# Two heads' state matmuls moved ahead of the scores in a chunked retention kernel

## The diff under test

In `retention_phase` the state matmuls of heads 0 and 1 (four matmuls, into PC) are issued before the scores of head 0, no longer behind the scores of head 7. Nothing else is changed.

```diff
+        for h in range(2):
+            kv_mms(h)
         for h in range(HH):
             scores(h)
             sevac(h)
-        for h in range(4):
+        for h in range(2, 4):
             kv_mms(h)
         for h in range(HH):
             inner(h)
```

## The program it belongs to

```python
qkv = hidden_states @ W_qkv                     # 1024 -> 1024 q, 1024 k, 2048 v
q = _apply_rotary(q, sin, cos, scale); k = _apply_rotary(k, sin, cos, 1.0 / scale)
retention = jnp.einsum('bhtd,bhsd->bhts', q, k) * dk ** (-0.5)
retention = retention * decay_mask[None]        # decay ** (n - m), causal
out = jnp.einsum('bhts,bhsv->bhtv', retention, v)
normed = ((g - mu) * jax.lax.rsqrt(var + GN_EPS)).reshape(b, t, V_DIM)
proj_out = jax.nn.silu(hidden_states @ W_g) * normed @ W_proj
# x = x + proj_out(layernorm(x)); then x = x + ffn(layernorm(x)), one expert per sequence
```

## The kernel as it stood

| quantity | value |
|---|---|
| time, median of 2 runs | 3064.07 us (3040.42 and 3087.73) |
| profiled execution, its own time | 3041.01 us |
| its span, slowest core (cores 2999.5 to 3039.4) | 3039.4 us |
| TensorE matmul busy | 1649.9 us (54%) |
| VectorE busy | 1229.6 us (40%) |
| ScalarE busy | 647.5 us (21%) |
| mean granted TensorE clock, core 0 | 0.731 |
| chain that ended last | PE 35%, DVE 19%, ACT 16%, DMA 16%, issue 10% |
| idle of TensorE ended by the projection's weights (L769 from DMA wp) | 116.2 us |

### One profiled run, no edit

The page is one execution under the profiler, slowest core; times in us unless marked ns, Lnnn a source line. Parts: engine busy times, 40 slices in busy tenths (PEclk is TensorE's granted clock), DMA queues, the critical chain, the costliest instruction groups (busy, mean ns, idle before and its releaser), DMA issues.

```text
span 3039.4 us, 28960 instructions; the slowest of 8 cores (2999.5 to 3039.4 us)
## 1 busy us (share of the span) xinstructions
PE 1649.9 (54%) x8174; PEld 838.0 (28%) x8174; DVE 1229.6 (40%) x2293; ACT 647.5 (21%) x1196; POOL 206.5 (7%) x336
## 2 busy tenths in 40 slices
PE   0056565565656656566556565656656655633232
PEld 0022232323232323233232323232323323322121
DVE  1013426262616263543526262616253353533433
ACT  0013222221222222222222222222222222221000
POOL 0100000000000000000000000000000000000100
PEclk6577777686877777777778686877777777866555
DMA  8883253545453534435354545453544534423575
GB/s 140 114 219 112 98 192 118 180 145 180 142 184 111 171 127 162 164 118 176 109 180 131 180 146 180 139 174 110 159 152 118 183 102 166 147 96 104 160 254 201
DMA packets 156945, 459.23 MB, mean 151 GB/s; under 512 B 14197, under 2 KB 26486, under 8 KB 146294
## 3 DMA queue, kind: packets, MB, share of 16 engines
q1 hardware_dynamic: 110262, 277.02, 29.7%
q0 software_dynamic: 37312, 113.26, 13.7%
q10 hardware_dynamic: 9216, 67.11, 5.9%
HBM read 432.17 MB, written 58.72 MB: 162 GB/s over the span
## 4 chain that ended last, share of the span: by engine, by line
PE 35%; DVE 19%; ACT 16%; DMA 16%; issue 10%; POOL 2%; DVEq 1%; ACTq 1%; POOLq 0%; SPq 0%; another core or an unknown queue 0%
DMA wp<-wproj_bf 7%; PE PA L572 6%; DMA wqkvg_bf<-wqkvg 4%; PE PA L769 4%; PE PA L506 4%; PE PC L382 4%; PE PB L506 4%; PE PB L769 3%; PE PC L572 3%; DMA outT<-out_sb 3%; ACT v_sb L582 3%; PE PD L572 2%; DVE gst L707 2%; POOL xp_sb L783 2%; DVE gst L704 2%
## 5 line engine op out<-in xcount | busy, mean ns | idle before, releaser
L371 DVE TENSOR_TENSOR ao_sb<-qs_sb 128x1024 bf16<-128x1024 bf16 x64 | 44.3, 692 | 792.8 <-ACT qs_sb L368 792.8
L572 PE MATMUL PA<-wnb,lnx_sb 128*128 128x512 bf16 x1024 | 337.6, 414 | 49.7 <-ACT v_sb L582 27.8
L572 PE MATMUL PC<-wnb,lnx_sb 128*128 128x512 bf16 x512 | 213.1, 416 | 238.0 <-ACT v_sb L582 212.4
L769 PE MATMUL PA<-ggT_sb,wp 128*128 128x256 bf16 x1024 | 245.1, 329 | 141.9 <-DMA wp<-wproj_bf 116.2
L769 PE MATMUL PB<-ggT_sb,wp 128*128 128x256 bf16 x1024 | 245.6, 330 | 23.9 <-ACT pe_sc L780 23.9
L506 PE MATMUL PA<-wnb,lnx_sb 128*128 128x512 bf16 x512 | 166.3, 407 | 160.2 <-DMA wnb<-wqkvg_bf 145.1
L572 PE MATMUL PD<-wnb,lnx_sb 128*128 128x512 bf16 x512 | 211.2, 412 | 14.6 <-ACT v_sb L582 6.5
L769 PEld LDWEIGHTS PA<-ggT_sb,wp 128*128 128x128 bf16 x1024 | 110.0, 116 | 205.1 <-issue 176.7
L506 PE MATMUL PB<-wnb,lnx_sb 128*128 128x512 bf16 x512 | 163.6, 403 | 3.1 <-ACT qbf L517 3.0
L453 POOL DMA_DIRECT2D wnb<-wqkvg_bf x128 | 69.5, 543 | 1345.7 <-PE PB L506 883.7
L572 PEld LDWEIGHTS PA<-wnb,lnx_sb 128*128 128x128 bf16 x1024 | 101.6, 103 | 198.5 <-issue 107.3
(11 more groups left out here) (216 smaller groups left out, 2669.9 us busy)
## 6 DMA issues: line engine op xcount, KB each, us to landing
wnb<-wqkvg_bf SPq DMA_DIRECT2D x256, 512.0 KB, 6.3
wp<-wproj_bf SPq DMA_DIRECT2D x256, 512.0 KB, 6.5
wnb<-wqkvg_bf POOLq DMA_DIRECT2D x128, 512.0 KB, 5.1
x<-xt ACTq DMA_DIRECT2D x16, 1024.0 KB, 5.0
tab<-tabs ACTq DMA_DIRECT2D x16, 1024.0 KB, 8.0
xp<-xp_sb ACTq DMA_DIRECT2D x16, 1024.0 KB, 9.3
x<-xp POOLq DMA_DIRECT2D x16, 1024.0 KB, 8.7
outT<-out_sb ACTq DMA_DIRECT2D x16, 1024.0 KB, 4.8
```

The lines of the kernel that those rows point to most:

```text
L572: S.op("tensor", lambda E, m=m, k=k, P=P, wb=wb: E.matmul(P, lnx_sb[:, k, m * 128:(m + 1) * 128], wb[:, k % 4, :], start=(k == 0), stop=(k ...
L769: S.op("tensor", lambda E, vtp=vtp, sub=sub, vt=vt, f=f, P=P, fo=fo: E.matmul(P[:, fo:fo + C], wp_sb[vtp % 4][:, sub, f * 128:(f + 1) * 12 ...
```

## Forecast, written ahead of the run

The prediction took a VectorE-ScalarE ladder to bound each chunk where the change acts; a later first mask multiply, 15 x 1.45 = 22 us, added to the profiled 3041 us made 3062 us, range 3036 to 3090.

## On the chip

New time over old: 1.0067, so slower.

The changed kernel takes 3061.03 us (median of 37 runs). The kernel before, which had only two timed runs when the prediction was made, has 3041.42 us over 35 runs. Some runs of an eight-core program fall into a slower state, as the one of 3087.73 us did; medians here are over all runs, ratios over the others alone. The ratio is 1.0067, 95% interval [1.005, 1.0085]: slower by 0.67%, about 20 us. The stated 3064.07 us, the median of 3040.42 and 3087.73, lay above what the kernel before usually takes.

What follows compares the result with a forecast made beforehand.

Steps and rivals of the forecast that it cites:

- the ladder of VectorE and ScalarE: In the retention: alternating VectorE and ScalarE steps, not TensorE, set the pace from first mask multiply to inner matmuls.
- cost nothing at their old place: Behind the scores of head 7: state matmuls lie inside the ladder, so taking two heads out gives back nothing.
- hold the scores until VectorE's late copy of PC is done: Ahead of head 0's scores: TensorE, in order, waits until 1399.24 us, then passes four matmuls in 0.85 us.
- the base of the sum: Whole kernel: 22 us were added to the profiled execution's 3041 us (faster timed run 3040.42 us), giving 3062 us.
- The size of the wait: At the retention's first mask multiply: start 1.4 to 1.5 us later, 15 x 1.45 = 22 us in all.
- The prediction's way to a clearly slower result: Inner matmuls: later clock rise, some 25 at 0.21 not 0.11 us, 43 us more, 3105 us; over 2% slower 0.04.
- The rival of a faster result: Old place: the two heads' 0.85 us would lie on the path, 14 us at best, 3027 us; over 2% faster 0.01.

## Afterwards

### Why the prediction had the mechanism right and the comparison wrong

**The mechanism.** The prediction said that the stretch is bounded by the ladder of VectorE and ScalarE, that the state matmuls cost nothing at their old place, and that at the new place they make TensorE hold the scores until VectorE's late copy of PC is done. The trace and the runs bear out each part, with 0.7 us in sixteen chunks as the cost at the old place. The main cause of the 0.67% is this: the moved state matmuls of heads 0 and 1 write PC (a PSUM tensor), VectorE's copy of PC from the chunk before ends only just before the retention's first mask multiply, and TensorE issues in order, so the scores that the mask multiply needs come behind the copy and behind four matmuls. VectorE waits 1.59 us for them, 15 times, 23.8 us in the trace of the changed kernel on core 0, where the kernel before has none of these waits. With the copy of PC (and the matmul that fills PC for it) moved ahead of VectorE's last operation of the normalisation, and the state matmuls left where the change put them, the waits are down to one of 1.6 us and the ratio to the kernel before is 0.9998 [0.9983, 1.0012].

The Trainium skill, in "TensorE: Matmul & The Clock Gate", section "The mechanism" of its third part, says that matmuls start and end in program order, without reordering. The traces here agree: the scores of head 0, which the kernel before could start 2.4 us ahead of the copy, started at 1417.38 us, behind a matmul that had waited 3.15 us for the copy.

**The two halves of the price.** A single column written to PC ahead of the scores, with no state matmul moved, made the kernel slower by 0.34% [0.19, 0.48]: in its trace the mask multiply waits 0.76 us. The remaining 1.59 - 0.76 = 0.83 us is mostly the four matmuls that pass after the copy's end (1416.58 to 1417.38 us, 0.80 us, less the 0.02 us of the single column); the other 0.05 us is the first scores matmul, behind which the next one starts after 0.22 us instead of 0.17 us. Four matmuls of the same size ahead of the scores that wrote a bank without a wait gave 1.0007 [0.9991, 1.0024]. So neither the place nor the amount of work costs anything by itself; the wait costs half, and it moves the matmuls from idle time into the path, which costs the other half.

**The step that failed: the base of the sum.** The prediction added 22 us to the 3041 us of the profiled execution (the faster of the two timed runs took 3040.42 us) and came to 3062 us, range 3036 to 3090. The time stated for the kernel before was the median of the two, 3064.07 us. Held against that, 3062 us forecasts a kernel that is 2 us faster, while the sum itself says 22 us slower, and the kernel became slower, by 20 us. The prediction did not say that its base differs from the stated time by more than its whole effect, nor which of the two it took for the kernel's usual time. The runs showed that the base of 3041 us was the usual time (3041.42 us over 35 runs), and that the stated one was too high: a median of two runs 47 us apart is no base for an effect of 22 us.

**The size of the wait.** The sum was 1.45 us x 15 = 22 us, and the trace has 1.67 us x 15 = 25.0 us. The mis-sized term is the start of the first mask multiply, 1.4 to 1.5 us later than before: it let the matmuls start at the very end of the copy, and the mask multiply at the very end of the scores. Both hand-overs take time. From the copy's end (1415.75 + 0.68 = 1416.43) to the first matmul it is 0.15 us, and from the end of the scores (1417.60 + 0.31 = 1417.91) to the mask multiply 0.11 us; the profile models the end of a matmul, so the second is rough.

That 3062 us lies 1 us from the measured 3061.03 us is partly luck. The 0.67% of 3041 us is 20 us [15, 26], which holds both 22 and 25 us. In the two profiled executions the mean span of the eight cores rose by 22.9 us (3024.4 to 3047.3 us). Whether something is given back in the stretches outside the retention stays open: TensorE's idle time for the projection's weights fell from 116.2 to 106.5 us on core 0 and rose from 103.5 to 111.4 us on core 6, which shows nothing either way.

**The rivals.** The prediction's way to a clearly slower result was that the emptier gap ahead of the inner matmuls (those that multiply `sT` and v, behind the ladder) lets TensorE's clock rise later: 25 of them per chunk at a pace of 0.21 in place of 0.11 us, 43 us in all. The trace shows that mechanism, at a small size. The sums over the 16 stretches from the first to the last of the 40 inner matmuls, core 0, before and after:

```profile
sum 126.62, PE 100.90 PEld 61.33 DVE 0.00 ACT 79.59 POOL 0.00; mean PE 6.31 PEld 3.83 DVE 0.00 ACT 4.97 POOL 0.00
```

```profile
sum 128.93, PE 108.66 PEld 64.45 DVE 0.00 ACT 79.59 POOL 0.00; mean PE 6.79 PEld 4.03 DVE 0.00 ACT 4.97 POOL 0.00
```

The granted clock in these stretches was 0.85 before and 0.77 after (mean), a mix of the two levels 1.2 and 2.4 GHz, and about three more matmuls per chunk ran at the pace of 0.21 us (188 in place of 136 in the program). The stretches grew by only 2.3 us in all, and TensorE's waits for ScalarE to empty the output banks shrank, from 25.3 to 19.1 us ahead of the first inner matmuls of the heads: part of what the slower matmuls took had been waiting time. The kernel with the two heads behind the scores of head 1 empties that gap as well; its stretches take 128.5 us on core 0, at a granted clock of 0.77, and it measured 1.0001 [0.9983, 1.0019]. So this adds about 2 us on core 0 to the 25 us, and is not the cause. The rival of a faster result, a gain at the old place, is the 0.7 us in sixteen ladders.

### What to carry to other kernels

On an engine that issues in order, an instruction is placed by when its buffers come free as much as by when its inputs are ready: before moving matmuls "earlier" into idle time, look for who last reads the PSUM tensor that they write, and when. Here the early place was idle, but the PSUM bank was not free; one instruction of a single column was enough to hold up the scores, and the work behind it then lay on the path. If such a wait must be had, put it behind the instructions that the critical engine needs next (the state matmuls behind the scores of head 1 cost nothing), or move the last reader of the buffer up in its own engine's order (the copy ahead of the 2.28 us operation). With that the kernel was as fast as before (0.9998); here no engine was held up by that operation ending later, which has to be looked at in another kernel.

### What the runs showed that was not expected

A wait moved from idle time to the path costs more than the sum of what is executed in it: the copy's end and the start of the waiting matmul are 0.15 us apart, the end of the scores and the start of the mask multiply 0.11 us. Together 0.26 of the 1.67 us per chunk are hand-overs between engines.

TensorE's long waits were no measure of their price. It waited 3.15 us for the copy both in the change and with the single column, at 1.67 and 0.84 us per chunk, and 2.40 us with the state matmuls behind the scores of head 1, at no price at all.

The emptied gap did lower TensorE's granted clock in the inner matmuls, from 0.85 to 0.77 on core 0, and yet cost 2.3 us in the whole program. The median duration of the first inner matmul of a head (269 ns before, 274 and 269 ns after) hides this; the count of matmuls at a pace of 0.21 us, 136 before and 188 after, shows it.
